# A first attention stage without one-row products, and a second attention with its products regrouped

## The chip, the cores and the metric

The kernel runs on the eight cores of one Trainium2 chip. Each core takes one of the eight images of the batch and runs the same program; nothing is exchanged between cores. The time of a run is the device time of the slowest core, in microseconds.

## The reference

One image is a matrix of C = 128 channels by T = 256 positions. The stages that matter here, for one image:

```
# stage 0: linear attention with 16 features
Q, K = wq x + bq, wk x + bk          # 16 x 256 each
V    = wv x + bv                     # 128 x 256
V    = (max(x) + mean(x)) * V        # per channel
Kf, Qf = softplus(K), softplus(Q)
KV   = Kf V^T                        # 16 x 128
norm = 1 / (Qf^T (sum(Kf) + 1e-6))
x    = x + gamma * (Qf^T KV * norm)
# stage 1: GroupNorm, 8-head attention over positions, projection, residual
# stage 2: LayerNorm, one-head attention of width 128 (softmax(q k^T) v), residual
# then: LayerNorm, mixture of 8 experts; LayerNorm, 8-head attention; LayerNorm, a small two-layer network
```

All data is float32.

## The kernel before, in words

Channels or positions lie on the 128 partitions; the 256 positions form two chunks (NCH = 2, index c). The program is written out by hand for each engine: PE (TensorE), ACT (ScalarE), DVE (VectorE), POOL (GpSimd) and SP, which issues most loads. Engines meet by semaphores, and each engine's order is the order of its code. Because every engine works through its list in order, a wait holds back all that is queued behind it.

[...] `keep_clock(n, bank)` (L373) issues n products of a 128x128 block of zeros, 2n pieces, whose result nobody reads; the code places them where PE would wait for other engines.

Stage 0, in the order of PE: four products of zeros (they wait for POOL's memset of `zeros`); the bias of K and Q as a product of one row of ones with one row of biases (L383); K and Q of both chunks (L387, 32 columns each); V of both chunks (L391, 128 columns each) and its bias, again of one row (L393); the small constant 1e-6 as a one-row product into the bank of the sums (L395). ACT turns K and Q into softplus with Abs, Exp and Ln (L826 to L828). DVE first copies V out of PSUM (L1006) and then makes `spk` (L1008). PE transposes the Q part (L400), forms KV and the sum of K (L404, 16 output partitions), and after DVE's copy `kvs` (L1016) and ACT's copy `spq` (L830), both with 16 partitions, multiplies them (L411). Then come DVE's reciprocal (L1019), the scalings, a transposition (L416), `x1` (L1024), the GroupNorm statistics with products of one column (L422 to L427) and `xn` (L1045). L511 is the first product of stage 1, q and k.

POOL writes constants, then waits for `in_b` (L329), then for `xn` (L343); after it come `x1b`, three folds of weights (L340) and 16 operations that split `w1` into a high and a low part (L358, L359).

Stage 2: `xs` (normalised tokens) is transposed to `x2`; `q2` is a folded weight `a8` times `x2` (L596); two products of zeros; scores (L601); minima on DVE (L1140); exponentials; transposition to `pt2` (L608). Then `ctx2` = `xs` times `pt2` (L613), a copy of each half (L914 on ACT, L1145 on DVE), and the output as `ctx2` times `mo[:, 8]` (L618), a folded weight with one more column that carries the softmax sum. DVE divides and adds to the tokens (L1149, L1150); LayerNorm statistics follow. PE goes on with a weight product (L622) and eight products of zeros.

Loads: SP issues `in_a` (x and the stage-0 weights) first and twelve more after it; ACT issues `row` and then `in_b` (identity, gamma, biases).

## Time and profile before

| | |
|---|---|
| median of 3 runs | 102.97 us (102.85 to 102.98) |
| profiled execution | 103.02 us |
| span from first to last instruction, slowest core (5) | 100.8 us |
| spans of the eight cores | 99.0 to 100.8 us |
| PE busy | 95.7 us (95%) |
| PE weight loads | 83.1 us (82%) |
| DVE, ACT, POOL busy | 55.9, 47.0, 26.5 us |
| read from HBM | 5.80 MB |

The profile is of one execution; views are of core 5, the slowest, unless another core is named. The profiled time is that of the whole execution, the span that of the instructions inside it. Lines L1 and up are lines of the kernel file. A row of the timeline gives start, duration, engine, line, operation, output<-inputs and what the engine waited for before it; neighbours of one kind are merged with their count.

### The profile page before, as it was taken

The page shows a single profiled execution, that of the slowest core. Times are in us where ns is not written, and L with a number is a line of the kernel's source. Part 1 is how long each engine was busy: PE and PEld are TensorE (multiplying, and loading weights), DVE is VectorE, ACT ScalarE, POOL GpSimd, SP SyncE. Part 2 cuts the span into 40 slices and gives each one's busy share as a digit, 9 for nine tenths or more (in the row PEclk, how much of TensorE's full clock was granted, in tenths as well). Part 3 has the DMA queues.
Part 4 walks back from the last instruction along what each step waited for, and adds up shares of the span by engine and source line. Part 5 has one row for each costly group of instructions (what it writes and reads, how often), then busy time and mean ns, then how long its engine had stood idle before and what let it go on. Part 6 is the DMA issues. An engine that isn't in the chain of part 4 may idle for free.

```text
span 100.8 us, 1871 instructions; the slowest of 8 cores (99.0 to 100.8 us)
## 1 busy us (share of the span) xinstructions
PE 95.7 (95%) x673; PEld 83.1 (82%) x673; DVE 55.9 (55%) x189; ACT 47.0 (47%) x110; POOL 26.5 (26%) x54
## 2 busy tenths in 40 slices
PE   5998999999899999899999999999999999999990
PEld 5845899979565498777999999899999999898880
DVE  0213242405965138465748534594669798798921
ACT  3221100027354433651439365943789787751740
POOL 7561000499999996000000000005000000000000
PEclk9999999999999999999999999999999999999999
DMA  2999999940000000000000000000000000000001
GB/s 47 203 289 308 329 309 345 288 187 7 0 0 0 0 0 7 3 0 0 0 0 0 7 3 0 0 0 0 7 0 0 0 0 0 10 0 0 0 0 52
DMA packets 2058, 6.04 MB, mean 60 GB/s; under 512 B 241, under 2 KB 1026, under 8 KB 1794
## 3 DMA queue, kind: packets, MB, share of 16 engines
q1 hardware_dynamic: 1904, 5.77, 18.8%
q10 hardware_dynamic: 146, 0.16, 0.5%
q8 instruction: 5, 0.08, 0.4%
q14 instruction: 3, 0.02, 0.1%
HBM read 5.80 MB, written 0.13 MB: 59 GB/s over the span
## 4 chain that ended last, share of the span: by engine, by line
PE 88%; DVE 7%; issue 1%; ACT 0%; POOL 0%; DVEq 0%; POOLq 0%
PE PS L376 15%; PE PS L656 8%; PE PS L491 4%; PE PS L738 4%; PE PS L729 4%; PE PS L750 3%; PE PS L481 2%; PE PS L431 2%; PE PS L640 2%; PE PS L741 2%; PE PS L440 2%; PE PS L715 2%; PE PS L645 2%; PE PS L641 2%; PE PS L719 2%; PE PS L716 2%
## 5 line engine op out<-in xcount | busy, mean ns | idle before, releaser
L376 PE MATMUL PS<-zeros 128*128 128x128 f32 x112 | 20.4, 336 | 1.1 <-POOL zeros L311 1.1
L376 PEld LDWEIGHTS PS<-zeros 128*128 128x128 f32 x112 | 18.4, 245 | 2.3 <-issue 1.1
L656 PE MATMUL PS<-w,hT 128*128 128x128 f32 x64 | 8.4, 277 | 0.0
L366 POOL TENSOR_TENSOR xs_hi<-xs,zeros 128x256 fp32r<-128x256 f32 x1 | 0.7, 725 | 29.0 <-DVE xs L1112 29.0
L656 PEld LDWEIGHTS PS<-w,hT 128*128 128x128 f32 x64 | 7.7, 191 | 0.5 <-issue 0.5
L930 ACT ACTIVATE hT<-PS,in_b 128x256 f32<-128x256 f32 x16 | 6.6, 472 | 2.9 <-PE PS L656 2.9
L1199 DVE SCALAR_TENSOR_TENSOR tok<-PS,comb,tok 128x128 f32<-128x128 f32 x16 | 4.9, 347 | 5.3 <-PE PS L656 5.2
L956 ACT ACTIVATE p<-PS,mn 128x256 f32<-128x256 f32 x16 | 6.7, 476 | 1.1 <-DVE mn L1220 0.6
L340 POOL TENSOR_TENSOR wfold<-wraw 128x1143 f32<-128x1143 f32 x3 | 6.3, 2085 | 0.0
L867 ACT ACTIVATE p<-PS 128x1024 f32<-128x1024 f32 x4 | 4.1, 1026 | 4.2 <-PE PS L481 4.2
L359 POOL TENSOR_TENSOR w_lo<-w,w_hi 128x256 fp32r<-128x256 f32 x8 | 5.8, 730 | 0.6
L1229 DVE TENSOR_TENSOR pt_lo<-PS,pt_hi 128x512 fp32r<-128x512 f32 x8 | 5.5, 682 | 0.8 <-ACT pt_hi L963 0.8
L358 POOL TENSOR_TENSOR w_hi<-w,zeros 128x256 fp32r<-128x256 f32 x8 | 5.8, 730 | 0.0
L1058 DVE TENSOR_REDUCE mx<-PS 128x2 fp32r<-128x512 f32 x8 | 5.0, 684 | 1.4 <-PE PS L458 1.4
L1222 DVE TENSOR_REDUCE mn<-PS 128x2 f32<-128x512 f32 x7 | 4.8, 688 | 1.3 <-PE PS L719 1.3
L750 PE MATMUL PS<-mo,ctx 128*128 128x129 f32 x32 | 5.1, 281 | 0.0
L1241 DVE SCALAR_TENSOR_TENSOR tok<-PS,rr,tok 128x128 f32<-128x128 f32 x16 | 4.9, 347 | 0.3
L963 ACT ACTIVATE pt_hi<-PS 128x512 fp32r<-128x512 f32 x8 | 4.8, 604 | 0.1
L729 PE MATMUL PS<-in_b,p 128*128 128x128 f32 x32 | 4.9, 273 | 0.0
L715 PE MATMUL PS<-x_hi,q_hi 128*128 128x256 f32 x16 | 4.6, 313 | 0.0
L750 PEld LDWEIGHTS PS<-mo,ctx 128*128 128x128 f32 x32 | 4.2, 190 | 0.5 <-ACT ctx L970 0.5
L970 ACT COPY ctx<-PS 128x256 f32<-128x256 f32 x8 | 3.0, 374 | 3.4 <-PE PS L741 3.3
(260 smaller groups left out, 219.9 us busy)
## 6 DMA issues: line engine op xcount, KB each, us to landing
w<-dram_w SPq DMA_DIRECT2D x2, 1024.0 KB, 14.0
wraw<-dram_wv SPq DMA_DIRECT2D x1, 576.0 KB, 6.8
woT<-dram_wo SPq DMA_DIRECT2D x1, 576.0 KB, 8.0
wraw<-dram_wq SPq DMA_DIRECT2D x1, 576.0 KB, 10.0
wraw<-dram_wk SPq DMA_DIRECT2D x1, 576.0 KB, 10.9
wf1raw<-dram_wf SPq DMA_DIRECT2D x1, 256.0 KB, 14.7
wf<-dram_wf SPq DMA_DIRECT2D x1, 256.0 KB, 14.8
in_a<-dram_a SPq DMA_DIRECT2D x1, 208.0 KB, 3.0
```

The source lines that it names most:

```text
L340: pool.tensor_tensor(wfold[i][:, :, 1:C], wraw[i][:, :, 1:C], wraw[i][:, :, 0:1].to_broadcast([P, NH, C - 1]), ALU.subtract).then_inc(fold ...
L358: st.link(pool.tensor_tensor(w1_hi[:, e, :], w1[:, e, :], zeros[:, :], ALU.add))
L359: pool.tensor_tensor(w1_lo[:, e, :], w1[:, e, :], w1_hi[:, e, :].bitcast(F32), ALU.subtract).then_inc(w1_split, 1)
L376: pe.matmul(PS[:, bank, 0:P], zeros[:, 0:P], zeros[:, 0:P], start=True, stop=True)
L656: i = pe.matmul(PS[:, bank, at:at + C], hT[:, e % 2, hc, P * c:P * c + P], w2[:, e, hc, :], start=(hc == 0), stop=(hc == HC - 1))
L715: pe.matmul(outp, qh, x_hi[:, 1, :], start=(c == 0 or h == 0), stop=False)
L729: i = pe.transpose(PS[:, PT3_BANK[h % 2], T * k + P * c:T * k + P * c + P], p3[:, h % 2, c, P * k:P * k + P], ident)
L750: i = pe.matmul(out3_place(h)[:, (C + 1) * c:(C + 1) * c + C + 1], ctx3[:, h % 2, P * c:P * c + P], mo[:, h, :], start=True, stop=True)
L930: act.activation(hT[:, e % 2, hc, :], PS[:, H_BANK[e % len(H_BANK)], T * hc:T * hc + T], ACT.Gelu, bias=bcol(B_B1 + HC * e + hc)).then_inc ...
L956: act.activation(p3[:, h % 2, c, :], s3_place(h, c), ACT.Exp, scale=-1.0, bias=mn3[:, h, c:c + 1]).then_inc(exp3_done, 1)
L1058: dve.tensor_reduce(mx1[:, p, i, :], PS[:, MAX_BANK[p][i], :].rearrange("p (c t) -> p c t", c=NCH), AX.X, ALU.max, negate=True).then_inc(m ...
L1229: dve.tensor_tensor(pt_lo[:, h % 2, :, :].rearrange("p k t -> p (k t)"), PS[:, PT3_BANK[h % 2], :], pt_hi[:, h % 2, :, :].rearrange("p k t ...
```

## The change

- K, Q and V of a chunk come from one product of 160 columns into one PSUM bank (`kqv0`), where before K and Q and V were separate.
- The bank is opened by a product of a blank constant of 512 columns; one more blank product of 128 columns follows. Both need no wait; the four products of zeros are gone.
- The bias of K and Q is loaded as 128 equal rows (`kqb`), and a selector `sel0` with ones in row 0 and zeros elsewhere picks one, so the product has 128 rows. The 1e-6 comes likewise from `epsm`. DVE writes these constants and zeroes `kvs` and `spq`, which now have 128 partitions.
- The bias of V leaves the product: `v0` gets a second column of ones, and `kvs` is formed as vb times the sum of K plus KV, with `vb` loaded as 16 rows.
- DVE makes `spk` before it copies V. Two products of zeros stand behind the start of the sums.
- ACT issues `kqb`, `in_b`, `vb`, `row`, in this order; PE waits for `row` only before stage 1.
- Stage 2: `xm2` = `x2` times `mo[:, 8]` is formed where the two products of zeros were, and DVE copies it out before the minima. The output is `pt2` times `xm2`; `ctx2`, its copies and L618 are gone.

```diff
-        v0 = sb("v0", [P, NCH, C + 1])
-        spq, epsrow = sb("spq", [M0, T]), sb("epsrow", [1, C + 1])
-        kvs = sb("kvs", [M0, C + 1])
+        ka, spk = sb("ka", [P, NCH, KQ0]), sb("spk", [P, NCH, KQ0])
+        v0 = sb("v0", [P, NCH, C + 2])
+        spq, vb = sb("spq", [P, T]), sb("vb", [M0, C + 1])
+        kqb, sel0, epsm = sb("kqb", [P, KQ0]), sb("sel0", [P, P]), sb("epsm", [P, C + 2])
+        kvs = sb("kvs", [P, C + 1])
...
-            pool.memset(v0[:, :, C:C + 1], 1.0)
-            pool.memset(epsrow[:, 0:C], 0.0)
-            pool.memset(epsrow[:, C:C + 1], SUM_EPS)
+            pool.memset(v0[:, :, C:C + 2], 1.0)
...
+            blank = nc.const_aps.tensor(0.0, [P, 512])
+
+            pe.matmul(PS[:, KQV0_BANK, :], blank[:, 0:P], blank, start=True, stop=False)
+            pe.matmul(PS[:, KQV0_BANK, 0:P], blank[:, 0:P], blank[:, 0:P], start=False, stop=False)
+            pe.wait_ge(pads_ready, 1)
+            pe.wait_ge(loaded["kqb"], 16)
+            pe.matmul(kqv0[:, :, 0:KQ0], sel0[:, :], kqb[:, :].unsqueeze(1).to_broadcast([P, NCH, KQ0]), start=False, stop=False)
             pe.wait_ge(zeros_ready, 1)
-            keep_clock(4, GN_BANK)
-            pe.wait_ge(consts_ready, 1)
-            pe.wait_ge(loaded["row"], 16)
-            pe.matmul(PS[:, KQ0_BANK, 0:NCH * 2 * M0], ones[0:1, :],
-                      row[:, R_BKQ0:R_BKQ0 + 2 * M0].unsqueeze(1).to_broadcast([1, NCH, 2 * M0]), start=True, stop=False)
+            pe.matmul(PS[:, GN_BANK, 0:SLOT], zeros[:, 0:P], zeros[:, 0:SLOT], start=True, stop=True)
+
             pe.wait_ge(loaded["a"], 16)
             for c in range(NCH):
-                i = pe.matmul(PS[:, KQ0_BANK, 2 * M0 * c:2 * M0 * c + 2 * M0], x_in[:, P * c:P * c + P], in_a[:, A_KQ:A_KQ + 2 * M0],
-                              start=False, stop=(c == NCH - 1))
-            i.then_inc(kq0_ready, 1)
-            for c in range(NCH):
-                pe.matmul(PS[:, V0_BANK, C * c:C * c + C], x_in[:, P * c:P * c + P], in_a[:, A_V:A_V + C],
-                          start=(c == 0), stop=False)
-            pe.matmul(PS[:, V0_BANK, 0:NCH * C], ones[0:1, :], row[:, R_BV0:R_BV0 + C].unsqueeze(1).to_broadcast([1, NCH, C]),
-                      start=False, stop=True).then_inc(v0_ready, 1)
-            pe.matmul(PS[0:M0, KSUM_BANK, 0:C + 1], ones[0:1, 0:M0], epsrow[:, :], start=True, stop=False)
+                i = pe.matmul(kqv0[:, c, :], x_in[:, P * c:P * c + P], in_a[:, A_KQV:A_KQV + KQV0], start=False, stop=(c == NCH - 1))
+            i.then_inc(kqv0_ready, 1)
+            pe.matmul(PS[0:M0, KSUM_BANK, 0:C + 2], sel0[:, 0:M0], epsm[:, :], start=True, stop=False)
+            keep_clock(2, GN_BANK)
             pe.wait_ge(loaded["b"], 16)
             pe.wait_ge(spk_done, 1)
             for c in range(NCH):
                 i = pe.transpose(PS[0:M0, SPQ_BANK, P * c:P * c + P], spk[:, c, M0:2 * M0], ident)
             i.then_inc(spqt_ready, 1)
+            pe.wait_ge(consts_ready, 1)
             pe.wait_ge(v0_done, 1)
             for c in range(NCH):
-                i = pe.matmul(PS[0:M0, KSUM_BANK, 0:C + 1], spk[:, c, 0:M0], v0[:, c, :], start=False, stop=(c == NCH - 1))
+                i = pe.matmul(PS[0:M0, KSUM_BANK, 0:C + 2], spk[:, c, 0:M0], v0[:, c, :], start=False, stop=(c == NCH - 1))
...
-            keep_clock(2, S2_BANK[0])
+            pe.wait_ge(mo_ready, 1)
+            for c in range(NCH):
+                i = pe.matmul(PS[:, XM2_BANK, (C + 1) * c:(C + 1) * c + C + 1], x2[:, P * c:P * c + P], mo[:, L2HEAD, :],
+                              start=True, stop=True)
+            i.then_inc(xm2_ready, 1)
...
+            pe.wait_ge(xm2_done, 1)
             for c in range(NCH):
                 pe.wait_ge(pt2_copied[c], 1)
                 for k in range(NCH):
-                    i = pe.matmul(PS[:, CTX2_BANK[c], 0:P], xs[:, 0, k, :], pt2[:, k, P * c:P * c + P], start=(k == 0), stop=(k == NCH - 1))
-                i.then_inc(ctx2_ready, 1)
-            pe.wait_ge(mo_ready, 1)
-            for c in range(NCH):
-                pe.wait_ge(ctx2_copied[c], 1)
-                pe.matmul(PS[:, OUT2_BANK[c], 0:C + 1], ctx2[:, P * c:P * c + P], mo[:, L2HEAD, :], start=True, stop=True).then_inc(out2_ready, 1)
+                    i = pe.matmul(PS[:, OUT2_BANK[c], 0:C + 1], pt2[:, k, P * c:P * c + P], xm2[:, k, :], start=(k == 0), stop=(k == NCH - 1))
+                i.then_inc(out2_ready, 1)
...
+            act.dma_start(kqb[:, :], d["kqb"]).then_inc(loaded["kqb"], 16)
+            act.dma_start(in_b[:, :], d["b"]).then_inc(loaded["b"], 16)
+            act.dma_start(vb[:, :], d["vb"]).then_inc(loaded["vb"], 16)
             act.dma_start(row[:, :], d["row"]).then_inc(loaded["row"], 16)
-            act.dma_start(in_b[:, :], d["b"]).then_inc(loaded["b"], 16)
             act.preload_act_table_set(EXP_LN)
-            act.wait_ge(kq0_ready, 1)
+            act.wait_ge(kqv0_ready, 1)
+            st.link(act.activation(ka[:, :, :], kqv0[:, :, 0:KQ0], ACT.Abs))
             kf = ka[:, :, :].rearrange("p c m -> p (c m)")
-            st.link(act.activation(kf, PS[:, KQ0_BANK, 0:NCH * 2 * M0], ACT.Abs))
             st.link(act.activation(kf, kf, ACT.Exp, scale=-1.0))
             act.activation(kf, kf, ACT.Ln, bias=1.0).then_inc(kqln_done, 1)
             act.wait_ge(spqt_ready, 1)
-            act.copy(spq[:, :], PS[0:M0, SPQ_BANK, 0:T]).then_inc(spq_done, 1)
+            act.wait_ge(pads_ready, 1)
+            act.copy(spq[0:M0, :], PS[0:M0, SPQ_BANK, 0:T]).then_inc(spq_done, 1)
...
+            dve.memset(sel0[:, :], 0.0).then_inc(dve_step, 1)
+            dve.memset(epsm[:, :], 0.0).then_inc(dve_step, 1)
+            dve.memset(kvs[:, :], 0.0)
+            dve.memset(spq[:, :], 0.0)
+            st.n = 2
+            dve.wait_ge(dve_step, 2)
+            dve.memset(epsm[:, C:C + 1], SUM_EPS)
+            dve.memset(sel0[0:1, :], 1.0).then_inc(pads_ready, 1)
             dve.wait_ge(loaded["a"], 16)
             dve.tensor_reduce(gmax[:, :], x_in, AX.X, ALU.max)
             st.link(dve.tensor_reduce(gsum[:, :], x_in, AX.X, ALU.add))
-            dve.wait_ge(v0_ready, 1)
-            dve.tensor_copy(v0[:, :, 0:C], PS[:, V0_BANK, 0:NCH * C].rearrange("p (c f) -> p c f", c=NCH)).then_inc(v0_done, 1)
             dve.wait_ge(kqln_done, 1)
-            dve.scalar_tensor_tensor(spk[:, :, :].rearrange("p c m -> p (c m)"), PS[:, KQ0_BANK, 0:NCH * 2 * M0], 0.0,
-                                     ka[:, :, :].rearrange("p c m -> p (c m)"), ALU.max, ALU.add).then_inc(spk_done, 1)
+            dve.scalar_tensor_tensor(spk[:, :, :], kqv0[:, :, 0:KQ0], 0.0, ka[:, :, :], ALU.max, ALU.add).then_inc(spk_done, 1)
+            dve.tensor_copy(v0[:, :, 0:C], kqv0[:, :, KQ0:KQV0]).then_inc(v0_done, 1)
             st.link(dve.scalar_tensor_tensor(gg[:, :], gsum[:, :], 1.0 / T, gmax[:, :], ALU.mult, ALU.add))
             dve.wait_ge(loaded["b"], 16)
             st.link(dve.tensor_scalar(gg[:, :], gg[:, :], bcol(B_GAMMA), None, ALU.mult))
             dve.wait_ge(ksum_ready, 1)
-            dve.tensor_copy(kvs[:, :], PS[0:M0, KSUM_BANK, 0:C + 1]).then_inc(kvs_done, 1)
+            dve.wait_ge(loaded["vb"], 16)
+            dve.scalar_tensor_tensor(kvs[0:M0, :], vb[:, :], PS[0:M0, KSUM_BANK, C + 1:C + 2], PS[0:M0, KSUM_BANK, 0:C + 1],
+                                     ALU.mult, ALU.add).then_inc(kvs_done, 1)
...
+            dve.wait_ge(xm2_ready, 1)
+            dve.tensor_copy(xm2[:, :, :], PS[:, XM2_BANK, 0:NCH * (C + 1)].rearrange("p (c f) -> p c f", c=NCH)).then_inc(xm2_done, 1)
```

## Rows read from the trace of the kernel before

**Rows 1.** Stretches of core 5: length, engines busy (instructions), granted clock, DMA.

```profile
...
12.00:15.00 3.00, 3.00 (x16) 3.00 (x16) 1.38 (x4) 0.36 (x1) 0.00 (x0) 1.00 0.97 311
...
```

**Rows 2.** Span and mean granted clock of single cores.

```profile
...
core 5: 100.8 us, clock 1.000
...
core 7: 99.0 us, clock 1.000
...
```

**Rows 3.** Chain that ended last, core 5, first half: start, length, piece.

```profile
...
5.86 1.16 PE PS L393 x2
...
17.75 2.77 PE PS L376 x12
...
46.30 0.87 PE PS L618 x4
...
48.03 1.78 PE PS L376 x16
...
```

**Rows 4.** Timeline of core 5, first stage.

```profile
...
3.78 1.06 PE L387 MATMUL PS<-in_a 128*128 128x32 f32 x4
...
4.88 0.23 ACT L826 ACTIVATE ka<-PS 128x64 f32<-128x64 f32 x1 [1.96 <-PE PS L387]
...
6.03 1.30 POOL L329 TENSOR_SCALAR pick<-in_b 128x256 fp32r<-128x256 f32 x4 [2.08 <-DMA in_b<-dram_b]
...
7.12 0.43 DVE L1006 COPY v<-PS 128x256 f32<-128x256 f32 x1 [2.61 <-PE PS L393]
...
7.46 0.22 DVE L1008 SCALAR_TENSOR_TENSOR spk<-PS,ka 128x64 f32<-128x64 f32 x1
...
7.82 0.59 PE L400 MATMUL PS<-in_b,spk 128*16 128x128 f32 x2 [0.28 <-DVE spk L1008]
...
9.49 0.28 DVE L1016 COPY kvs<-PS 16x129 f32<-16x129 f32 x1 [1.21 <-PE PS L404]
...
10.46 1.23 PE L411 MATMUL PS<-kvs,spq 16*128 16x129 f32 x4
...
11.73 0.17 DVE L1019 RECIPROCAL rden<-PS 128x2 f32<-128x2 f32 x1 [1.96 <-PE PS L411]
...
13.73 0.48 DVE L1024 SCALAR_TENSOR_TENSOR x<-PS,gg,in_a 128x256 f32<-128x256 f32 x1 [1.45 <-PE PS L416]
...
18.60 0.41 DVE L1045 TENSOR_SCALAR xn<-x1c,gsc,in_b 128x256 f32<-128x256 f32 x1
...
21.23 1.13 PE L511 MATMUL PS<-xn,wqkv 128*128 128x256 f32 x4
...
```

**Rows 5.** Timeline of core 7, the same stage.

```profile
...
13.53 1.76 PE L376 MATMUL PS<-zeros 128*128 128x128 f32 x10
13.77 0.48 DVE L1024 SCALAR_TENSOR_TENSOR x<-PS,gg,in_a 128x256 f32<-128x256 f32 x1 [1.45 <-PE PS L416]
...
16.30 1.58 PE L376 MATMUL PS<-zeros 128*128 128x128 f32 x12
...
17.49 0.41 DVE L1045 TENSOR_SCALAR xn<-x1c,gsc,in_b 128x256 f32<-128x256 f32 x1
...
18.43 1.13 PE L511 MATMUL PS<-xn,wqkv 128*128 128x256 f32 x4
...
```

**Rows 6.** Timeline of core 5, second attention.

```profile
...
41.98 0.69 DVE L1132 SCALAR_TENSOR_TENSOR a_lo<-PS,a_hi 128x512 fp32r<-128x512 f32 x1 [1.22 <-ACT a_hi L897]
...
43.21 0.86 DVE L1140 TENSOR_REDUCE mn<-PS 128x1 f32<-128x256 f32 x2 [0.54 <-PE PS L601]
...
45.85 0.27 ACT L914 COPY ctx<-PS 128x128 f32<-128x128 f32 x1 [0.80 <-PE PS L613]
...
46.76 0.17 DVE L1149 RECIPROCAL rr<-PS 128x1 f32<-128x1 f32 x1
...
```

**Rows 7.** Timeline of cores 7 and 5, second LayerNorm, the same line.

```profile
...
37.14 1.25 DVE L1099 SCALAR_TENSOR_TENSOR t<-y,t 128x1 f32<-128x1 f32 x2
...
39.83 0.34 DVE L1099 SCALAR_TENSOR_TENSOR t<-y,t 128x1 f32<-128x1 f32 x2
...
```

More of the change, by code:

```diff
@@ L40 @@
 LN_EPS, GN_EPS, SUM_EPS = 1e-5, 1e-5, 1e-6
-A_X, A_KQ, A_V = 0, T, T + 2 * M0
-NA = A_V + C
+KQ0 = 2 * M0
+KQV0 = KQ0 + C
+A_X, A_KQV = 0, T
+NA = A_KQV + KQV0
 B_GAMMA, B_GNG, B_GNB, B_FB2 = 0, 1, 2, 3
@@ L100, in build @@
         e0row = sb("e0row", [1, P])
-        ka, spk = sb("ka", [P, NCH, 2 * M0]), sb("spk", [P, NCH, 2 * M0])
-        v0 = sb("v0", [P, NCH, C + 1])
-        spq, epsrow = sb("spq", [M0, T]), sb("epsrow", [1, C + 1])
-        kvs = sb("kvs", [M0, C + 1])
+        ka, spk = sb("ka", [P, NCH, KQ0]), sb("spk", [P, NCH, KQ0])
[3 more added lines that the diff above has]
+        kvs = sb("kvs", [P, C + 1])
         rden = sb("rden", [P, NCH])
@@ L143, in build @@
         p2, pt2 = sb("p2", [P, NCH, T]), sb("pt2", [P, NCH, T])
-        ctx2 = sb("ctx2", [P, T])
+        xm2 = sb("xm2", [P, NCH, C + 1])
         rr2 = sb("rr2", [P, NCH])
@@ L175, in build @@
         loaded = {k: sem(f"loaded_{k}") for k in (
-            "a", "b", "s", "row", "wqkv1", "wproj", "wq", "wk", "wv", "wo", "w1", "w2", "wf1", "wf2", "b2")}
+            "a", "b", "s", "row", "kqb", "vb", "wqkv1", "wproj", "wq", "wk", "wv", "wo", "w1", "w2", "wf1", "wf2", "b2")}
         dve_step, act_step, pool_step = sems("dve_step act_step pool_step")
@@ L205, in build @@
             "x2_done q2_ready q2_done s2_ready min2_done exp2_done pt2_ready")
-        ctx2_ready, out2_ready, out2_added = sems("ctx2_ready out2_ready out2_added")
+        xm2_ready, xm2_done, out2_ready, out2_added = sems("xm2_ready xm2_done out2_ready out2_added")
         pt2_copied = [sem(f"pt2_copied{c}") for c in range(NCH)]
-        ctx2_copied = [sem(f"ctx2_copied{c}") for c in range(NCH)]
         route_ready, rl_done, rexp_done, comb_done, combt_ready, combt_done, b2_ready = sems(
@@ L503, in residual @@
                 pe.matmul(PS[:, TOK_BANK[c], 0:C], x1b[:, P * c:P * c + P], ident, start=True, stop=False)
+            pe.wait_ge(loaded["row"], 16)
             pe.matmul(PS[:, V_BANK, 0:NCH * C], ones[0:1, :], row[:, R_BV1:R_BV1 + C].unsqueeze(1).to_broadcast([1, NCH, C]),
@@ L912, in _ @@
             act.copy(pt2[:, :, 0:P], PS[:, PT2_BANK[0], 0:T].rearrange("p (k t) -> p k t", k=NCH)).then_inc(pt2_copied[0], 1)
-            act.wait_ge(ctx2_ready, 1)
-            act.copy(ctx2[:, 0:P], PS[:, CTX2_BANK[0], 0:P]).then_inc(ctx2_copied[0], 1)
             act.wait_ge(var_done[1], NCH)
@@ L1143, in _ @@
             dve.tensor_copy(pt2[:, :, P:T], PS[:, PT2_BANK[1], 0:T].rearrange("p (k t) -> p k t", k=NCH)).then_inc(pt2_copied[1], 1)
-            dve.wait_ge(ctx2_ready, 2)
-            dve.tensor_copy(ctx2[:, P:T], PS[:, CTX2_BANK[1], 0:P]).then_inc(ctx2_copied[1], 1)
             for c in range(NCH):
@@ L1324 @@
             eye, (grp[:, None] == grp[None, :]) * 0.25], axis=1),
-        "row": np.concatenate([bqkv[2 * C:], np.tile(f["L2_ffn_br"], NCH), f["L3_attn_bo"],
-                               f["L0_conv_bk"], f["L0_conv_bq"], f["L0_conv_bv"]])[None, :],
+        "row": np.concatenate([bqkv[2 * C:], np.tile(f["L2_ffn_br"], NCH), f["L3_attn_bo"]])[None, :],
+        "kqb": rows(np.concatenate([f["L0_conv_bk"], f["L0_conv_bq"]])),
+        "vb": np.broadcast_to(np.concatenate([f["L0_conv_bv"], np.zeros(1, np.float32)])[None, :], (M0, C + 1)),
         "wqkv1": f["L1_conv_w_qkv"].T,
```

11 lines of the change are left out of this document (5 added, 6 removed).

## The prediction

> **What bounds the kernel now.** I read the busy shares first. TensorE is busy nearly all the time, but a good part of that is products of zeros issued to keep it at work, so a busy TensorE is not yet a bound. The chain of waits says which of those products stand on the path: twelve zero pieces hold it for 2.77 us at 17.75 us, and sixteen of the same shape hold it for 1.78 us at 48.03 us [rows 3]. That is 231 ns a piece early and 111 ns later. [...] The stretch 12 to 15 us shows a granted clock of 1.00 with TensorE busy for 3.00 of 3.00 us and only 16 pieces done [rows 1]: the clock column does not record the low level of the start, the spacing of pieces does.
>
> Next I compared cores, since the slowest sets the time. Core 5 needs 100.8 us, core 7 99.0 us [rows 2]. Until x1 they are equal: it starts at 13.73 and 13.77 us [rows 4, 5]. Then core 7 runs its twelve zero pieces at the full level from 16.30 us, while core 5 still has the low level at 17.75 us [rows 3, 5]. The q and k products (L511) start at 18.43 us on core 7 and at 21.23 us on core 5 [rows 4, 5]. From there to the end core 7 takes 99.03 - 18.43 = 80.60 us and core 5 79.57 us. The reader is to see two bounds in the first 21 us: a serial chain over PE, ACT and DVE, and a TensorE at half speed whose zero products then outlast the work they bridge.
>
> Core 7 gives 1.0 us back because DVE reaches the second LayerNorm while POOL still splits w1: two 128x1 operations take 1.25 us on core 7, and on core 5, where POOL has finished, 0.34 us [rows 7].
>
> **The change, part by part.** Terms are for core 5, each between two of its rows.
>
> 1. *Start of PE to the first transposes (L387 to L400).* Before: 7.82 - 3.78 = 4.04 us. The V products and the one-row bias product end the chain's piece at 5.86 + 1.16 = 7.02 us [rows 3]; DVE copies V at 7.12 and only then makes spk at 7.46, though its inputs stood near 5.7 us (ACT from 4.88, three operations like the one of 0.23 us, some 0.8 us with their handing over) [rows 4]. After: one product of 160 columns per chunk. [...] I take 2.9, a saving of 1.1 us (1.5 at best). The ident load is a floor: POOL gets in_b at 6.03 us [rows 4], and my transposes come at 6.7.
>
> 2. *Transposes to reciprocal (L400 to L1019).* Before 3.91 us. At the low level nearly all stays: 3.6 to 3.9, for the 128-row spq and kvs no longer follow full-row zeros with 16 rows, which no row prices by itself. At the full level ten pieces (L400, L404, L411) take 0.12 us less each, 1.2, and the four zeros ahead of L411 no longer outlast kvs, which stands at 9.49 + 0.28 = 9.77 us while L411 starts at 10.46 [rows 4], 0.6: so 2.1. The new kvs operation reads the same 16x129 as the copy; I take its cost as equal. If the level rises in this stretch, 2.5.
>
> 3. *Reciprocal to x1 (L1019 to L1024).* Before 2.00 us. Six zeros and two transposes hold PE for eight pieces, of which all but two lie behind other work once they take 111 ns: eight times 0.12, so 1.0 less; 1.1 with handing over.
>
> 4. *x1 to the end of xn.* Core 5: 19.01 - 13.73 = 5.28. Core 7, mostly at the full level: 17.90 - 13.77 = 4.13 [rows 4, 5]. I take 4.05.
>
> 5. *xn to L511.* Core 5: 2.22, because zeros and the one-row L506 still run at the low level; core 7: 0.53.
>
> 6. *L511 to the end.* Core 7's 80.60. POOL's chain (x1b, three folds, the splits) starts at the end of xn, so it meets the second LayerNorm as on core 7; I therefore keep the 1.0 us of stall. Bounds: 79.6 as on core 5, and 80.6.
>
> 7. *Second attention.* The two zero products become two of 129 columns: same pieces, no cost. They need a copy of xm2 on DVE, behind a_lo (41.98 + 0.69 = 42.67 us) and ahead of the minima (43.21 us) [rows 6]. A copy of 128x256 out of PSUM took 0.43 us [rows 4], so it ends near 43.1: hidden by 0.1 us, and 0.43 us if that cover is gone. The context products now give the output. Its first half stands when ctx2's did, 45.85 us, where the reciprocal ran at 46.76: 0.9 us earlier [rows 6]. On PE the filler behind it ended at 48.03 + 1.78 = 49.81 and now ends 0.87 us earlier, as L618 is gone from the chain, so it just lets the next transposes come 0.87 us earlier [rows 3]. I take 0.85, between 0.4 and 0.9.
>
> 8. *Loads and constants.* The bias for K and Q arrives as 128 rows of 128 bytes ahead of in_b. No row shows such a load; the nearest are in_a, whose product starts at 3.78 us, and in_b, the second issue of ACT, used at 6.03 us [rows 4]. kqb is the first issue and a small part of in_a's size, so it lands between 0 (hidden) and 0.3 us behind in_a's place; I take 0.1. vb and row are needed at 8 us and later. Six DVE memsets, each at most the 0.43 us of DVE's 128x256 copy [rows 4], end by 3.4 us: hidden behind the same wait. ACT's two further issues put its table load later by about 1 us, still over before 4.88 us. The slowest core also tends to be one whose in_a is late; 0.2 us for that.
>
> *The clock.* PE was busy for 3.00 of 3.00 us in 12 to 15 us on core 5 and stayed at the low level [rows 1], so the rise does not follow from busy time alone. On core 7 it came by 16.30 us, in or right after a run of ten full 128x128 zeros, which took 1.76 us [rows 5]. Up to 11.7 us no core had such a run: one-row, 16-row and 16-column pieces lay between. [...] I take the rise to come before 7.5 us on most cores and before 10 us on the last.
>
> [...]
>
> **Sum.** 3.78 + 2.9 + 2.5 + 1.1 + 4.05 + 0.53 = 14.9 us for L511, against 21.23. Plus 80.6, minus 0.85, plus 0.3 (term 8): 94.9 us of span against 100.8. The profiled execution took 103.02 us, 2.2 more than its span; its time stands 0.05 above the median of 102.97. So 94.9 + 2.2 = 97.1 us.
>
> **The rivals.**
>
> *The rise stays late on the slowest core.* For it: a busy TensorE did not bring it before [rows 1]. Against: the low-level stretch then held one-row and 16-row pieces that are gone. The gain is then 1.1 + 0.3 + 0.3 + 0.85 = 2.6 us: 100.4 us. If it came at core 7's place, 1.8 - 0.2 us less, 98.8.
>
> *The second attention gives nothing*, because the xm2 copy pushes the minima or the PE filler outlasts the norm: 97.1 + 0.85 = 97.9, say 98.0.
>
> *The clock falls back, and the kernel is slower.* With the rise before 10 us, the filler, counted for the low level, lasts half as long, and PE idles for part of the stretch between x1 and L511. If the level fell there and stayed low until the second attention, 20.8 us from L511 to a_lo on core 5 [rows 4, 6] of which at least half is PE, that costs 10 us or more: about 107. It becomes slower than before once more than about 6 us of PE time is lost. Against it: core 7 ran the same stretch at the full level, with gaps, and kept it.
>
> **Numbers.** Forecast 97.1 us, 0.66; late rise (98.5 to 100.7), 0.19; second attention without gain (97.5 to 98.5), 0.08; fall, 0.06; nothing measurable, 0.01. The likeliest case alone spans 95.8 (early rise on all cores: 1.1 less in terms 1 and 2) to 98.3 (rise near 10 us: 1.2 more). The range 95.6 to 99.9 adds the second attention's case and part of the late rise. Two runs of this kernel that differ by under 0.2% can't be told apart. Faster 0.93, same 0.01, slower 0.06.
>
> **What would show it.** Zero pieces 111 ns apart by 10 us on every core; spk near 6.0 us and ahead of the V copy; L511's counterpart near 15 us; cores within 1 us of each other; the second reciprocal of attention two 0.9 us nearer to its transposes; DVE's slow 128x1 operations in the second LayerNorm still there. Spacing of 213 ns beyond 14 us, or a return to it after 10 us, would prove me wrong; so would a first product well behind in_a.

## The result, and the profile after

| | before | after |
|---|---|---|
| median, runs of one series | 102.91 us (102.8 to 102.98, 4 runs) | 98.75 us (98.3 to 98.94, 4 runs) |
| ratio | | 0.9595, 95% interval 0.9565 to 0.9625 |
| profiled execution | 103.02 us | 98.94 us |
| span of the slowest core | 100.8 us (core 5) | 96.9 us (core 7) |
| q and k product, range over the cores | 18.43 to 21.23 us | 15.82 to 17.11 us |
| PE busy | 95.7 us | 90.0 us |

The kernel is 4.2 us faster; the forecast was 97.1 us, with a range of 95.6 to 99.9. The time is in the range and 1.65 us above the likeliest value. All rows of after are of core 7, the slowest, unless another core is named. Here and below, medians are over all executions, while ratios leave out the few in which a die ran slow or the time was over 1.5% above the fastest.

The chain that ended last, first stage; the columns are start, length and piece, as in [rows 3]:

```profile
0.73 3.28 DMA kqb<-dram_kqb
...
4.15 0.66 PE PS L385 x2
4.80 0.43 PE PS L387 x2
...
9.51 1.15 PE PS L376 x4
...
15.11 1.45 PE PS L376 x12
...
44.07 1.78 PE PS L376 x16
```

The chain now starts at a load, the small `kqb`, whose product the change put ahead of K, Q and V. In the kernel before, the chain of core 5 started with POOL's memset of `zeros` and PE's products of it, and no load stood in its first 7 us:

```profile
0.74 0.32 POOL zeros L311
1.10 2.07 PE PS L376 x8
...
```

The twelve zero pieces ahead of the q and k product now take 1.45 us instead of 2.77 [rows 3]; the four pieces of L376 at 9.51 us still take 1.15, which is the low level: on the timelines four such pieces take 1.22 us at it (this core, 9.44 us) and 0.71 us at the full level (core 0, 8.68 us). The sixteen pieces at 44.07 us take the same 1.78 us as before and end at 45.85 instead of 49.81 us.

The timeline of the same core, in the columns of [rows 4], with the operations that answer to that group:

```profile
3.83 0.42 DVE L1014 TENSOR_REDUCE gmax<-in_a 128x1 f32<-128x256 f32 x1 [2.14 <-DMA in_a<-dram_a]
4.15 0.66 PE L385 MATMUL PS<-kqb,sel 128*128 128x64 f32 x2 [0.90 <-DMA kqb<-dram_kqb]
5.02 1.38 PE L391 MATMUL PS<-in_a 128*128 128x160 f32 x4
7.35 0.22 DVE L1017 SCALAR_TENSOR_TENSOR spk<-PS,ka 128x64 f32<-128x64 f32 x1 [2.77 <-ACT ka L832]
7.49 0.41 DVE L1018 COPY v<-PS 128x256 f32<-128x256 f32 x1
7.89 0.64 PE L399 MATMUL PS<-in_b,spk 128*16 128x128 f32 x2
11.29 0.17 DVE L1030 RECIPROCAL rden<-PS 128x2 f32<-128x2 f32 x1 [1.33 <-PE PS L411]
12.46 0.48 DVE L1035 SCALAR_TENSOR_TENSOR x<-PS,gg,in_a 128x256 f32<-128x256 f32 x1 [0.61 <-PE PS L416]
16.15 0.41 DVE L1056 TENSOR_SCALAR xn<-x1c,gsc,in_b 128x256 f32<-128x256 f32 x1
17.11 1.13 PE L512 MATMUL PS<-xn,wqkv 128*128 128x256 f32 x4
```

`in_a` is there at 3.83 us. PE has run dry and waits 0.90 us for `kqb` until 4.15; then the bias product and a zero product, queued ahead of the real work, hold it until 5.02 us, 1.19 us after `in_a` was there. In [rows 4] the first product started at 3.78 us. The loads themselves were close together; the list of DMA issues of this core gives size and time from issue (both near 0.73 us) to landing:

```profile
in_a<-dram_a SPq DMA_DIRECT2D x1, 208.0 KB, 3.1
kqb<-dram_kqb ACTq DMA_DIRECT2D x1, 16.0 KB, 3.3
```

The second LayerNorm and the second attention of the same core, against [rows 6, 7]:

```profile
34.87 1.02 DVE L1104 TENSOR_SCALAR centred<-tok,mv 128x128 f32<-128x128 f32 x2
35.81 1.25 DVE L1110 SCALAR_TENSOR_TENSOR t<-y,t 128x1 f32<-128x1 f32 x2
38.87 0.69 DVE L1143 SCALAR_TENSOR_TENSOR a_lo<-PS,a_hi 128x512 fp32r<-128x512 f32 x1 [1.22 <-ACT a_hi L902]
39.48 0.41 DVE L1149 COPY xm<-PS 128x258 f32<-128x258 f32 x1
40.11 0.86 DVE L1153 TENSOR_REDUCE mn<-PS 128x1 f32<-128x256 f32 x2 [0.21 <-PE PS L606]
42.80 0.17 DVE L1160 RECIPROCAL rr<-PS 128x1 f32<-128x1 f32 x1 [0.38 <-PE PS L619]
```

The `xm2` copy ends at 39.89 us, 0.22 us ahead of the minima, so it stays hidden. From the start of `a_lo` to the reciprocal it is 3.93 us, against 46.76 - 41.98 = 4.78 us in [rows 6]. The slow 128x1 pair of [rows 7] is still there.

### The profile page after: what moved, and what is told of

Read it like the earlier page. It is cut to its first block, busy times and chain, and to the rows that moved or that the text cites. A ratio compares the mean times of both kernels' runs of the same rounds, so it can differ in the third digit from the quotient of the medians.

```text
span 96.9 us, 1862 instructions; the slowest of 8 cores (95.5 to 96.9 us)
## 1 busy us (share of the span) xinstructions
PE 90.0 (93%) x665; PEld 77.5 (80%) x665; DVE 57.5 (59%) x195; ACT 46.6 (48%) x109; POOL 26.4 (27%) x52
## 4 chain that ended last, share of the span: by engine, by line
PE 82%; DVE 9%; DMA 3%; issue 2%; ACT 1%; DVEq 0%; ACTq 0%
PE PS L376 9%; PE PS L658 8%; PE PS L491 4%; PE PS L740 4%; PE PS L731 4%; PE PS L752 4%; DMA kqb<-dram_kqb 3%; PE PS L481 3%; PE PS L431 2%; PE PS L642 2%; PE PS L743 2%; PE PS L440 2%; PE PS L647 2%; PE PS L643 2%; PE PS L717 2%; PE PS L718 2%
## 5 line engine op out<-in xcount | busy, mean ns | idle before, releaser
L376 PE MATMUL PS<-zeros 128*128 128x128 f32 x104 | 15.4, 291 | 0.0
L376 PEld LDWEIGHTS PS<-zeros 128*128 128x128 f32 x104 | 13.9, 203 | 1.4 <-issue 1.3
```

Source lines behind the costliest of these rows:

```text
L376: pe.matmul(PS[:, bank, 0:P], zeros[:, 0:P], zeros[:, 0:P], start=True, stop=True)
```

## The experiments

The first four kernels ran in one series with the kernel before at 103.06 us, the next four in one with 102.94, the next three in one with 102.92, the last beside 103.08. The changed kernel ran in none of these series (its own had the kernel before at 102.91), so a difference of a few tenths from it says little. The table gathers what they gave; "q and k" is the start of the first product of stage 1 over the eight cores, read from the timelines of the profiled execution.

| kernel | median us | ratio to before, 95% interval | q and k, us |
|---|---|---|---|
| the changed kernel | 98.75 | 0.9595 (0.9565 to 0.9625) | 15.82 to 17.11 |
| 1 bias behind the products | 98.9 | 0.9602 (0.9535 to 0.9669) | 14.40 to 16.50 |
| 2 before + new second attention | 101.99 | 0.9895 (0.9876 to 0.9913) | 18.43 to 21.15 |
| 3 L411 with 16 rows | 98.79 | 0.9572 (0.9543 to 0.9602) | 15.85 to 16.88 |
| 4 blanks of one row | 98.93 | 0.9598 (0.9551 to 0.9645) | 15.89 to 17.30 |
| 5 as 1, blanks of one row | 98.29 | 0.9547 (0.9485 to 0.9609) | 14.84 to 16.57 |
| 6 as 1, loads moved, bias in in_a | 98.22 | 0.9551 (0.9500 to 0.9603) | 14.50 to 16.65 |
| 7 POOL pauses its splits | 97.27 | 0.9455 (0.9400 to 0.9510) | 15.53 to 16.46 |
| 8 before with full rows | 103.15 | 1.0023 (0.9989 to 1.0056) | 17.25 to 20.52 |
| 9 as 8, in_b first | 101.05 | 0.9822 (0.9754 to 0.9890) | 16.67 to 18.44 |
| 10 as 1, bias in in_b, pause | 96.90 | 0.9391 (0.9355 to 0.9426) | 14.51 to 16.18 |
| 11 as 10, one more zero product | 96.65 | 0.9338 (0.9269 to 0.9406) | 14.56 to 16.11 |
| 12 as 10, two more | 95.81 | 0.9300 (0.9251 to 0.9349) | 14.44 to 15.47 |

**1. Is the wait for kqb the missing time?** The bias product moves behind K, Q, V:

```diff
-            pe.wait_ge(pads_ready, 1)
-            pe.wait_ge(loaded["kqb"], 16)
-            pe.matmul(kqv0[:, :, 0:KQ0], sel0[:, :], kqb[:, :].unsqueeze(1).to_broadcast([P, NCH, KQ0]), start=False, stop=False)
...
             pe.wait_ge(loaded["a"], 16)
             for c in range(NCH):
...
+            pe.wait_ge(pads_ready, 1)
+            pe.wait_ge(loaded["kqb"], 16)
+            pe.matmul(kqv0[:, :, 0:KQ0], sel0[:, :], kqb[:, :].unsqueeze(1).to_broadcast([P, NCH, KQ0]), start=False,
+                      stop=True).then_inc(kqv0_ready, 1)
```

> The changed kernel with one move: the selector product that adds the bias of K and Q stands behind the two 160-column products instead of ahead of them, so these wait for in_a alone. Theory 1 (the late kqb is the term the forecast mis-sized: it held PE from about 3.3 to 4.15 us on the slowest core, and the products began at 5.02 instead of 3.8): the products begin within 0.1 us of the landing of in_a, ACT starts 0.6 to 0.9 us earlier than the 6.44 us of the changed kernel, and the time falls by 0.6 to 1.3 us from 98.75, to 97.5 to 98.1. Rival (the late products cost nothing, the chain being bound by in_b or by the filler behind them): ACT starts earlier but the reciprocal does not, and the time stays within 0.3 us of 98.75.

The products now start with `in_a`, at 3.36 to 3.88 us, and TensorE reaches its full level sooner than in any kernel so far. Yet the median is the same. Its four executions spread from 98.36 to 99.79 us; in the two longest the slowest core had a mean granted clock of 0.982 and 0.965 (no trace of them was kept), and the other two took 98.36. The timeline of its core 2, the slowest:

```profile
3.52 1.04 PE L388 MATMUL PS<-in_a 128*128 128x160 f32 x4
4.98 0.71 PE L376 MATMUL PS<-zeros 128*128 128x128 f32 x4
5.68 0.22 DVE L1017 SCALAR_TENSOR_TENSOR spk<-PS,ka 128x64 f32<-128x64 f32 x1 [1.43 <-ACT ka L832]
6.84 0.39 PE L399 MATMUL PS<-in_b,spk 128*16 128x128 f32 x2 [1.15 <-DMA in_b<-dram_b]
9.54 0.34 DVE L1026 SCALAR_TENSOR_TENSOR kvs<-vb,PS 16x129 f32<-16x129 f32 x1 [2.42 <-DMA vb<-dram_vb]
```

Four zero pieces take 0.71 us at 4.98 us, where after needed 1.22 us at 6.88: the full level. `spk` comes at 5.68 instead of 7.35. Then two later loads bind: `in_b` costs the transposes 1.15 us and `vb` costs `kvs` 2.42 us. On six of eight cores `kvs` waits 0.9 to 2.4 us for `vb`; on the two where it does not (cores 0 and 3) the span is 94.1 and 94.4 us. So the cost of `kqb`'s place is real: the products start 0.8 to 1.7 us earlier, core by core. On the slowest core most of it was taken back by the next loads in the queue, and the median hides a few tenths more. `vb` also landed somewhat later here than in after (5.5 to 7.7 us after its issue, against 5.1 to 6.7). The theory's time missed; the rival's time was met, but not its mechanism, as the slowest reciprocal came at 10.68 us instead of 11.29.

**2. The second attention alone**, put into the kernel before: `xm2`, its copy and the new output products, and nothing of stage 0.

```diff
-            keep_clock(2, S2_BANK[0])
+            pe.wait_ge(mo_ready, 1)
+            for c in range(NCH):
+                i = pe.matmul(PS[:, XM2_BANK, (C + 1) * c:(C + 1) * c + C + 1], x2[:, P * c:P * c + P], mo[:, L2HEAD, :],
+                              start=True, stop=True)
...
```

> The kernel before with the second attention of the change alone. Theory: the output of the attention stands 0.8 to 0.9 us earlier, the rest is unchanged: 102.9 - 0.8 = 102.1 us, between 101.9 and 102.3. Rival (the copy of xm2 pushes the minima, or PE's filler outlasts the norm): 102.6 us or more.

101.99 us, 1.1 less than the 103.06 of its series: inside the theory's range, and a little more than its 0.8 to 0.9. The first stage is as before (q and k product 18.43 to 21.15 us), so this gain owes nothing to an earlier rise to the full level or to the loads.

**3 and 4. Which rows bring the rise to the full level?** In one kernel L411 reads 16 rows again; in another the two blanks read one row.

```diff
-                pe.matmul(PS[:, W0_BANK[c], 0:C + 1], spq[:, P * c:P * c + P], kvs[:, :], start=True, stop=True).then_inc(w0_ready, 1)
+                pe.matmul(PS[:, W0_BANK[c], 0:C + 1], spq[0:M0, P * c:P * c + P], kvs[0:M0, :], start=True, stop=True).then_inc(w0_ready, 1)
```

```diff
-            pe.matmul(PS[:, KQV0_BANK, :], blank[:, 0:P], blank, start=True, stop=False)
+            pe.matmul(PS[:, KQV0_BANK, :], blank[0:1, 0:P], blank[0:1, :], start=True, stop=False)
```

> The changed kernel with the product of spq and kvs (L411) over 16 rows again instead of 128. Theory A (rows count for the clock only where the engine would else be at the edge; the rise on most cores comes before or around this product): cores whose rise came before 10 us in the changed kernel keep it, those whose rise came after it lose up to 3 us of full level; and each change of row count costs some 0.3 us: time 99.0 to 100.5. Rival (rows do not matter for the clock): 98.9 to 99.1, by the gap alone.

> The changed kernel with the two blank products at the start over one row instead of 128, the same columns and so the same TensorE time. Theory (the clock's early rise needs full-row products): the rise comes later than in the changed kernel on the cores that had it at 8 to 9 us, by 1 to 6 us, and the time grows to 99.5 to 101. Rival (busy time is what counts): rises and time as in the changed kernel, 98.4 to 99.1.

Neither moved the time or the rise. For L411 that says little about rows: its product comes at about 10 us, when the group of zeros ahead of it had already begun to speed up on every core (0.71 to 1.10 us instead of 1.22). For the blanks it says that in the changed kernel as it stands their full rows bought nothing. It does not say why: PE pauses for `kqb` behind the blanks, and whatever they had done could be lost there.

**5. The blanks again, now with no pause behind them** (experiment 1 with one-row blanks):

> The changed kernel with the bias of K and Q behind the K, Q, V products (the first experiment, 98.9 us, full level by 4.0 to 6.2 us on all cores), and its two blank products reduced to one row at unchanged widths. Without the pause for the bias between blanks and products this is the test that the earlier one-row-blank run could not be. Theory A (full rows in the blanks bring the early rise): full level comes at 7.5 to 10 us, as in the changed kernel, the K, Q, V pieces are 267 ns apart, the q and k product 0.7 to 1.2 us later on each core; 99.5 to 100.1. Rival B (being busy without a pause is enough, with any rows): full level by 6.2 us, same time within 0.4 us: 98.5 to 99.3.

Two cores whose `in_a` landed alike. Experiment 1, core 7:

```profile
3.67 1.38 PE L388 MATMUL PS<-in_a 128*128 128x160 f32 x4
...
5.48 0.71 PE L376 MATMUL PS<-zeros 128*128 128x128 f32 x4
```

The one-row version, core 5:

```profile
3.65 1.43 PE L388 MATMUL PS<-in_a 128*128 128x160 f32 x4
...
5.88 1.22 PE L376 MATMUL PS<-zeros 128*128 128x128 f32 x4
```

The first four zero pieces behind the products take 1.16 to 1.23 us on all eight cores with one-row blanks, and 0.71 us on six of eight with full rows (0.82 and 0.99 on the others). The blanks take the same time in both kernels (2.04 us for the first in both, 0.63 and 0.62 for the second on these cores); only the rows in use differ. The kernels ran in different series, but core 0 of experiment 6, with full rows and in the same series as the one-row version, also had 0.71. So the full rows of the blanks do bring the rise forward, as theory A said of the level. Of the time it was wrong: 98.3 us instead of at least 99.5. `vb` was late on fewer cores (it ends the wait on core 4 alone, 1.34 us), because PE came later to it and because it landed earlier, 5.3 to 6.9 us after its issue. So no run shows what this earlier rise is worth by itself with the loads in these places.

So having an instruction under way is not what brings the full level: PE had the blanks under way for the same 2.04 and 0.62 to 0.63 us in both kernels, and in [rows 1] it was busy for 3.00 of 3.00 us at the low level.

**6. Loads moved forward**: the bias columns ride in `in_a`; ACT issues `in_b` without its group matrix, then `vb`, then that matrix.

```diff
-            act.dma_start(kqb[:, :], d["kqb"]).then_inc(loaded["kqb"], 16)
-            act.dma_start(in_b[:, :], d["b"]).then_inc(loaded["b"], 16)
+            act.dma_start(in_b[:, 0:B_GMAT], d["b"][:, 0:B_GMAT]).then_inc(loaded["b"], 16)
             act.dma_start(vb[:, :], d["vb"]).then_inc(loaded["vb"], 16)
+            act.dma_start(in_b[:, B_GMAT:NB], d["b"][:, B_GMAT:NB]).then_inc(loaded["gm"], 16)
```

> The first experiment (bias of K and Q behind the products, 98.9 us) with its late loads moved forward: the 32 bias columns ride at the end of in_a, so the bias has no load of its own; in_b goes first on ACT's queue without its 128 group-matrix columns, vb second, those columns third. Theory A (in the first experiment the gain of the earlier start was eaten by in_b and vb, vb by 0.9 to 2.4 us on six of eight cores): no product or DVE operation of the first attention waits for vb, rden at 8.9 to 9.7 us on every core, L512 at 14.4 to 15.3 us, time 97.0 to 97.9. Rival B (the waits only change place: in_a, 16 KB larger, or the group columns land later, or the filler outlasts the gain): 98.5 to 99.1.

Timeline of core 2:

```profile
4.12 1.44 PE L390 MATMUL PS<-in_a 128*128 128x160 f32 x4 [0.55 <-DMA in_a<-dram_a]
...
6.35 1.22 PE L378 MATMUL PS<-zeros 128*128 128x128 f32 x4
...
9.09 0.34 DVE L1027 SCALAR_TENSOR_TENSOR kvs<-vb,PS 16x129 f32<-16x129 f32 x1 [1.39 <-PE PS L405]
```

No wait for `vb` is left. But `in_a` now lands at 3.61 to 4.44 us instead of 3.24 to 3.86, PE is idle ahead of the products again, and on seven of eight cores the first zero pieces take 1.22 or 1.23 us. Core 0, with the earliest `in_a` (3.61), kept the full level and its q and k product at 14.50 us. The time, 98.22 us, came out between the two ranges, 0.3 us from either, and by the rival's mechanism. The pause does not explain every core: core 3 idled only 0.19 us and stayed at the low level, while core 1 of experiment 1 had idled 0.30 us and reached the full one.

**7. The stall of term 6.** POOL holds back its last four splits of `w1`:

```diff
             for e in range(E):
+                if e == 6:
+                    pool.wait_ge(norm_done[0], NCH)
                 st.link(pool.tensor_tensor(w1_hi...
```

> The changed kernel (98.75 us) in which POOL leaves the last four of its sixteen splits of w1 until the second LayerNorm has its rows; nothing else changed. Theory A (the kept stall of term 6: DVE's two 128x1 operations of 1.25 us and its centring of 1.02 us are slow because POOL is splitting beside them): 0.34 and about 0.49 us, time 97.7 to 97.95. Rival B (the stall is not POOL's, or the splits left over delay the experts by as much): 98.6 to 99.0.

The same two lines of the second LayerNorm (core 7; two source lines further down):

```profile
34.18 0.47 DVE L1106 TENSOR_SCALAR centred<-tok,mv 128x128 f32<-128x128 f32 x2
34.58 0.46 DVE L1112 SCALAR_TENSOR_TENSOR t<-y,t 128x1 f32<-128x1 f32 x2
...
35.70 0.72 POOL L360 TENSOR_TENSOR w_hi<-w,zeros 128x256 fp32r<-128x256 f32 x1 [2.90 <-DVE xs L1125]
```

1.02 and 1.25 us have become 0.47 and 0.46. From the first statistics to the transposes it takes 35.48 - 33.23 = 2.25 us instead of 3.66, and the median fell by 1.5 us. The stall was POOL's, and 0.4 us larger than the prediction held it; the time is 0.4 us under theory A's range.

**8 and 9. The kernel before with full rows.** Selector products instead of one-row products, padded `kvs` and `spq`, widths and order as before. Experiment 8, one of its three products:

```diff
-            pe.matmul(PS[:, V0_BANK, 0:NCH * C], ones[0:1, :], row[:, R_BV0:R_BV0 + C].unsqueeze(1).to_broadcast([1, NCH, C]),
+            pe.matmul(PS[:, V0_BANK, 0:NCH * C], sel0[:, :], row[:, R_BV0:R_BV0 + C].unsqueeze(1).to_broadcast([P, NCH, C]),
```

> The kernel before (102.9 us) with only the row counts changed: its three one-row products of the first attention (bias of K and Q, bias of V, the 1e-6) become 128-row products through a selector with ones in row 0, and the W0 product reads copies padded with zero rows. Widths, order and number of products stay. Theory A (rows in use bring the clock's rise earlier): the twelve zero pieces behind x1 are 111 ns apart on all cores, not only on the best, the q and k product starts before 18.4 us on every core (before: 18.4 to 21.2), time 100.3 to 101.8. Rival B (rows do not matter; the changed kernel's earlier rise came from the wide products and from having no pause): spacing and q and k as before, 102.7 to 103.2.

Timeline of its core 0:

```profile
1.88 0.37 ACTq L821 DMA_DIRECT2D in_b<-dram_b  x1
...
10.78 0.59 PE L400 MATMUL PS<-in_b,spk 128*16 128x128 f32 x2 [2.98 <-DMA in_b<-dram_b]
```

The experiment had a flaw of its own: ACT waited for the zeroing of `row`, so `in_b` was issued at 1.88 us and landed up to 4.7 us later than in [rows 4]. The time, 103.15 us, is the rival's, but not by its mechanism: the rows did act. On core 2, where `in_b` came in 5.7 us and held nothing up, the q and k product starts at 17.25 us, 1.2 us ahead of the best core of before, and the zeros ahead of the W0 products are at the full level. No core of before had that level before 13.4 us.

```profile
10.17 0.71 PE L375 MATMUL PS<-zeros 128*128 128x128 f32 x4
```

Experiment 9 issues it first, and moves the bias of K and Q behind their products:

```diff
+            act.dma_start(in_b[:, :], d["b"]).then_inc(loaded["b"], 16)
             act.wait_ge(row_zero, 1)
             act.dma_start(row[0:1, :], d["row"]).then_inc(loaded["row"], 16)
-            act.dma_start(in_b[:, :], d["b"]).then_inc(loaded["b"], 16)
```

> The full-row version of the kernel before once more, with the flaw of its first run mended: there the larger constant tile put the issue of in_b from about 1.2 to 1.88 us, and in_b landed at 7.7 to 10.8 us and held the transposes. Now in_b is the first issue of ACT, row the second, and the bias of K and Q stands behind the K and Q products. Theory A (the rows in use, and the rise that they bring, are the main part of the gain of the first stage): no wait for in_b, x1 to the end of xn 4.1 us on every core, the q and k product at 16.3 to 17.8 us on every core, time 98.9 to 100.3. Rival B (the earlier rise with the old widths gives little): 101.5 to 102.9.

The time of landing of `in_b`, from the lists of DMA issues (line, count, KB, median us from issue to landing): the kernel before (core 5), experiment 8 (core 0), experiment 9 (core 5).

```profile
in_b<-dram_b ACTq DMA_DIRECT2D x1, 159.0 KB, 4.6
```

```profile
in_b<-dram_b ACTq DMA_DIRECT2D x1, 159.0 KB, 8.9
```

```profile
in_b<-dram_b ACTq DMA_DIRECT2D x1, 159.0 KB, 3.6
```

Experiment 9 is 1.9 us faster than before, between the ranges of both theories. Its slowest core, 5, still shows 1.22 us for four zero pieces at 9.94 us, but its twelve behind x1 run at the full level:

```profile
9.94 1.22 PE L375 MATMUL PS<-zeros 128*128 128x128 f32 x4
...
16.30 1.58 PE L375 MATMUL PS<-zeros 128*128 128x128 f32 x12
```

So full rows, with `in_b` in time, remove the late cores at 21.2 us, as theory A held. The three edits of this kernel, the rows, `in_b` first and the bias moved back, were not taken apart; only core 2 of experiment 8 shows the rows without the other two. Together they do not bring the rise as far forward as the changed kernel with its loads in order: in the group of zeros ahead of the W0 products three of eight cores are still at the low level, near 10 us.

**10 to 12. Closing the pause.** The bias columns ride in `in_b`, so that `in_a` keeps its size; the order of experiment 6 and POOL's pause stay. Experiments 11 and 12 add `keep_clock(1, GN_BANK)` and `keep_clock(2, GN_BANK)` ahead of the wait for `in_a`, nothing else.

```diff
             pe.matmul(PS[:, GN_BANK, 0:SLOT], zeros[:, 0:P], zeros[:, 0:SLOT], start=True, stop=True)
+            keep_clock(1, GN_BANK)
             pe.wait_ge(loaded["a"], 16)
```

> The changed kernel with the bias of K and Q behind the products; its 32 columns ride with in_b, which goes first on ACT's queue without the 128 group-matrix columns, vb second, those third; in_a as small as in the changed kernel; and the pause of POOL's last splits. Theory A (the early full level of the first experiment needs in_a to land before PE has paused for long; in_a is again as early as there): in_a lands at 3.3 to 3.9 us, full level by 6.3 us on most cores, rden at 8.6 to 9.3 us there, the slowest core's q and k product 15.0 to 16.0 us, time 95.2 to 96.5. Rival B (in_a is late because in_b now goes beside it, as in the run with the bias in in_a; the pause of 0.3 to 0.9 us ahead of the products returns and with it the level's rise at 9 to 10.5 us): 96.6 to 97.2.

> The same kernel as the one before it in this call, with one more product of zeros (two pieces, 0.43 us at the low level) behind the blanks, so that PE is busy until about 4.0 us instead of 3.6. Theory A (a pause of PE right ahead of the first products puts off the rise): full level by 6.5 us on every core whose in_a lands by 4.2 us, the q and k product 14.5 to 15.3 us on all, time 94.9 to 95.7, 0.3 to 1.2 below its neighbour. Rival B (the pause has no part in it; the added product only delays cores with an early in_a by up to 0.5 us): same as its neighbour or up to 0.4 us slower.

> The last kernel (96.65 us median, its eight cores but one at the full level by 7.2 us; on that one in_a came at 4.46 us, 0.38 us after PE had run dry) with two more products of zeros instead of one ahead of the first products, so that PE is busy until about 4.4 us. Theory A (no pause ahead of the products, early rise on every core): zero pieces 111 ns apart by 7.2 us on all cores whose in_a lands by 4.5 us, the q and k product 14.7 to 15.4 us on all, time 95.5 to 96.3 us. Rival B (the rise depends on something else in those 2 us, or each core just pays the longer filler): the slowest core rises past 9 us or all start 0.4 us later without a gain, 96.6 to 97.2.

Experiment 10, core 4, where `in_a` landed at 4.27 us:

```profile
4.29 1.43 PE L392 MATMUL PS<-in_a 128*128 128x160 f32 x4 [0.72 <-DMA in_a<-dram_a]
...
6.52 1.22 PE L380 MATMUL PS<-zeros 128*128 128x128 f32 x4
```

Experiment 11, core 5, with `in_a` at 4.25 us:

```profile
3.36 0.74 PE L380 MATMUL PS<-zeros 128*128 128x128 f32 x2
...
4.27 1.25 PE L393 MATMUL PS<-in_a 128*128 128x160 f32 x4 [0.16 <-DMA in_a<-dram_a]
...
5.94 0.71 PE L380 MATMUL PS<-zeros 128*128 128x128 f32 x4
```

The same landing, a pause of 0.72 against 0.16 us, and the full level by 5.94 us only in the second. But the second also had two more full-row pieces behind it, and the pause is not the whole of it. PE on core 2 of experiment 10 waited for no load and was idle only 0.10 us, and it stayed at the low level:

```profile
3.67 1.43 PE L392 MATMUL PS<-in_a 128*128 128x160 f32 x4
...
5.90 1.22 PE L380 MATMUL PS<-zeros 128*128 128x128 f32 x4
```

So experiments 10 to 12 do not tell the closed pause from the added work. Experiment 1 against the changed kernel speaks for the pause: it adds no product, only moves one, and its first zero group is fast on all eight cores (0.71 to 0.99 us) instead of on none. Core 2 here shows that something else moves the rise too; what it is stays open. Over the cores: the first zero group behind the products takes 0.71 us on one of eight in experiment 10, on six in 11 and on seven in 12. In 11 one core had `in_a` at 4.46 us, idled 0.38 us, rose late and set the time, so its median is only 0.25 us below its neighbour's, with intervals that overlap. In 12 the q and k product starts at 14.44 to 15.47 us on every core, and the median is 95.81 us: the fastest version of this study. It is 2.9 us below the changed kernel, of which POOL's pause alone gave 1.5 (experiment 7). One of its executions still took 97.3 us, with one core 1.7 us behind the next; no trace of it was kept. Of the expectations, 10 met its rival's time and mechanism, 11 fell between its two theories, and 12 met theory A's time.

## Why the prediction was right, and where it missed

Term by term, core 7 of after against the forecast sum. The columns close: 17.11 us for the q and k product, where 14.9 + 0.3 was forecast.

| term | forecast us | measured us |
|---|---|---|
| start of the products (3.78 and term 8) | 4.1 | 5.02 |
| 1, start to transposes | 2.9 | 7.89 - 5.02 = 2.87 |
| 2, transposes to reciprocal | 2.5 | 11.29 - 7.89 = 3.40 |
| 3, reciprocal to x1 | 1.1 | 1.17 |
| 4, x1 to the end of xn | 4.05 | 16.56 - 12.46 = 4.10 |
| 5, to the q and k product | 0.53 | 0.55 |
| 6 and 7, to the end | 79.75 | 79.8 |
| outside the span | 2.2 | 2.0 |

- **What bounds the kernel**: held. The gain lies where [rows 3 to 5] put it, the first stage, and the slowest core's q and k product moved 4.1 us. Behind it core 7 of after needs 79.8 us, core 5 of before 79.57: the second attention's gain and POOL's stall, which that core 5 did not have, nearly cancel.
- **Terms 1, 3, 4, 5**: held within 0.1 us. No row of before shows the 2.9 us of term 1, which were the author's estimate; in after the stretch took 2.87 us on core 7, of which the four pieces of 160 columns, at 5.02 us, take 1.38. `spk` comes 2.33 us after the products' start and ahead of the V copy.
- **Term 8 is the step that failed**, and not by the landing. "It lands between 0 (hidden) and 0.3 us behind in_a's place; I take 0.1." On core 7 `kqb` landed at 0.73 + 3.28 = 4.01 us, 0.18 behind `in_a` at 3.83, and on the other cores it lay 0.1 to 0.2 us behind as well: inside that range. What the term left out is what stood behind the wait. PE starts the bias product at 4.15 us, and this and a zero product take 0.87 us before the products that need nothing but `in_a`. From `in_a` to the first of them it is 0.32 + 0.87 = 1.19 us, where 0.1 was put down; against 4.1 the start at 5.02 is 0.9 late. The prediction's own sign of being wrong, "a first product well behind in_a", was there. Experiment 1 shows the term: with the bias product behind them the products start 0.8 to 1.7 us earlier, core by core. That the median did not follow shows the next loads, `in_b` and `vb`, which the prediction held to be early enough.
- **Term 2: the value belongs to a level that rises in time.** The forecast had the rise before 7.5 us on most cores and before 10 on the last. On no core of after is the zero group ahead of the transposes at the full level. On core 7 the four pieces at 9.51 us are still at the low one, and the term costs 3.40 us. Core 0 rose ahead of its second group, at 8.68 us, and there the term is 2.50:

```profile
7.51 0.64 PE L399 MATMUL PS<-in_b,spk 128*16 128x128 f32 x2
...
8.68 0.71 PE L376 MATMUL PS<-zeros 128*128 128x128 f32 x4
...
10.01 0.17 DVE L1030 RECIPROCAL rden<-PS 128x2 f32<-128x2 f32 x1 [0.81 <-PE PS L411]
```

- **Why the rise was late**: the rise before 7.5 us was the author's estimate, and no row shows it. It left out that the wait for `kqb` breaks off the full-row products for 0.90 us: on core 7 the two blanks run from 0.78 to 3.25 us and the bias product starts at 4.15. With the bias behind the products (experiment 1) the full level is there by 5.0 to 5.6 us on six cores, so the late rise of after hangs on the same placement as term 8. That the full rows of the blanks have a part in it is shown by experiment 5; that the pause as such has one is likely by experiment 1, while experiments 10 to 12 change the amount of full-row work with it. The prediction's "Up to 11.7 us no core had such a run" hardly held either: every core of before ran eight zero pieces for 2.07 us from 1.10 us on, two pieces fewer than the ten of [rows 5], and stayed at the low level. One-row products came next.
- **Terms 6 and 7**: held. The `xm2` copy was hidden by 0.22 us, and the second attention alone gives 1.1 us (0.85 forecast). POOL's stall stayed, as forecast; removed, it gives 1.5 us, not 1.0, as core 5 of before was not a bare measure of it.
- **Signs**: `spk` came at 6.95 to 7.42 us and not near 6.0, the q and k product at 15.82 to 17.11 and not near 15, the cores lay 1.4 us apart and not within 1, and on core 7 zero pieces still ran at the low level past 10 us.
- **Rivals**: TensorE did not fall back to the low level (the sixteen pieces at 44.07 us take 1.78 us), the second attention gave its gain. The measured time lies in the interval of the late rise (98.5 to 100.7), but not by its mechanism: it was priced for a rise at 16 us, and the twelve zero pieces ran at the full level on every core. The sum was right where it was read from rows, and too low by the work queued behind one wait and by the rise that this wait put off. That the time still fell into the range is no proof of the forecast rise before 7.5 us: no core had it.

How the 4.2 us divide, if the parts add up: 1.1 from the second attention (experiment 2); 1.9 from full rows together with `in_b` first and the bias moved back (experiment 9); the remaining 1.2 are the joined product, the blanks and the new order together, less the stall that the slowest core now has. No run took these apart.

## What to carry to other kernels

Price a wait by what is queued behind it, and not by the load alone: here the load came 0.18 us behind `in_a` and the first real product 1.19. A product that adds a bias should not stand ahead of the real work on a load of its own, even one of 16 KB (3.28 us to landing): put it behind, and let its bytes ride with a load that is needed anyway. When such a wait is removed, look at the next load on the same queue before counting the gain. And where TensorE starts at its low level, as here (eight zero pieces in 2.07 us at the start of before), give it full-row products without a break until the real ones begin. In experiments 6, 10 and 11 the cores whose fill ended 0.38 us or more too early rose late (first zero group 1.22 or 1.23 us, against 0.71), though one core that idled only 0.10 us (core 2 of experiment 10) did so as well.
